# First layer: high and low activations in one 512-column matmul, two drains a tile, the factors B split once on 64 rows, and weight spills issued ahead of two sets of stores

**Profile.** One profiled execution on the slowest core, in us unless ns is written; L12 is line 12 of the kernel. 1 busy time (PEld: TensorE's weight loads), 2 busy tenths in 40 slices (PEclk: granted clock), 3 DMA queues, 4 the chain that ended last, 5 costly groups with the idle time before them and its releaser, 6 DMA issues.

```text
span 736.9 us, 12144 instructions
## 1 busy us (share of the span) xinstructions
PE 721.7 (98%) x4800; PEld 666.0 (90%) x4800; DVE 532.6 (72%) x591; ACT 433.2 (59%) x539; POOL 102.0 (14%) x195
## 2 busy tenths in 40 slices
PE   4999999999999999999999999999999999999998
PEld 4999998888999999888899999888889999988886
DVE  5798789957898997993747968482289699748022
ACT  6486667455598986645326957433358699643210
POOL 5000011131021111140530200000001112001010
PEclk9999999999999999999999999999999999999999
DMA  8997788498489879779999996725547888764532
GB/s 304 403 344 247 289 290 341 142 366 307 160 288 368 295 239 356 264 282 404 379 384 397 304 359 197 268 102 207 196 132 258 312 306 283 261 225 167 190 136 107
DMA packets 61067, 200.12 MB, mean 272 GB/s; under 512 B 7746, under 2 KB 14402, under 8 KB 61010
## 3 DMA queue, kind: packets, MB, share of 16 engines
q1 hardware_dynamic: 43090, 134.24, 51.5%
q0 software_dynamic: 17344, 64.58, 23.8%
q10 hardware_dynamic: 576, 0.52, 0.2%
HBM read 156.84 MB, written 42.47 MB: 270 GB/s over the span
## 4 chain that ended last, share of the span: by engine, by line
PE 91%; DVE 4%; DMA 3%; SPq 1%; ACT 0%; issue 0%
PE bank L1154 28%; PE bank L1155 28%; PE bank L1156 28%; PE bank L1220 4%; DMA w_lo_f<-w_dram 2%; PE bank L1227 2%; DVE w_lo L823 2%; DMA w_lo_f<-mask_dram 1%; DVE lora_b L974 1%; DVE act L891 0%; DVE act L903 0%; DVE val L885 0%; SPq L308 0%; SPq L343 0%; ACT w_hi L554 0%
## 5 line engine op out<-in xcount | busy, mean ns | idle before, releaser
L1154 PE MATMUL bank<-act,w_hi 128*128 128x256 f32 (+1 forms) x1472 | 466.3, 317 | 12.0 <-DVE w_lo L1131 10.5
L1155 PE MATMUL bank<-act,w_hi 128*128 128x256 f32 (+1 forms) x1472 | 465.8, 316 | 0.0
L1156 PE MATMUL bank<-act,w_lo 128*128 128x256 f32 (+1 forms) x1472 | 465.3, 316 | 0.0
L1154 PEld LDWEIGHTS bank<-act,w_hi 128*128 128x128 f32 x1472 | 282.0, 192 | 28.8 <-DVE w_lo L1131 10.5
L1156 PEld LDWEIGHTS bank<-act,w_lo 128*128 128x128 f32 x1472 | 281.9, 191 | 17.8
L1155 PEld LDWEIGHTS bank<-act,w_hi 128*128 128x128 f32 x1472 | 282.1, 192 | 16.0
L823 DVE TENSOR_TENSOR w_lo<-w_lo_f,w_hi 128x1024 fp32r<-128x1024 f32 x147 | 179.0, 1219 | 56.4 <-ACT w_hi L554 56.3
L554 ACT ACTIVATE w_hi<-w_lo_f 128x1024 fp32r<-128x1024 f32 (+1 forms) x149 | 155.2, 1044 | 72.8 <-PE bank L1156 21.2
L551 ACT ACTIVATE val<-bank,bias 128x512 f32<-128x512 f32 x96 | 64.1, 681 | 89.8 <-PE bank L1156 89.7
L870 DVE SCALAR_TENSOR_TENSOR w_lo_f<-w_lo_f,coeff_sb,aux 128x1024 f32<-128x1024 f32 x64 | 81.8, 1278 | 29.7 <-ACT w_lo_f L583 28.0
L554 ACT ACTIVATE act<-val 128x512 fp32r<-128x512 f32 (+1 forms) x120 | 71.3, 600 | 51.6 <-DVE val L962 25.0
(11 more groups left out here) (44 smaller groups left out, 307.1 us busy)
## 6 DMA issues: line engine op xcount, KB each, us to landing
w_lo_f<-w_dram SPq DMA_DIRECT2D x91, 512.0 KB, 6.5
w_lo_f<-mask_dram SPq DMA_DIRECT2D x64, 512.0 KB, 4.3
kept_hi<-w_hi POOLq DMA_DIRECT2D x28, 512.0 KB, 6.3
kept_lo<-w_lo POOLq DMA_DIRECT2D x28, 512.0 KB, 7.7
aux<-w_dram POOLq DMA_DIRECT2D x32, 448.0 KB, 4.8
w_lo<-kept_lo SPq DMA_DIRECT2D x28, 512.0 KB, 3.5
w_hi<-kept_hi SPq DMA_DIRECT2D x28, 512.0 KB, 4.4
lora_b_f<-lb_dram SPq DMA_DIRECT2D x16, 512.0 KB, 7.3
```

What stands on the lines that cost most here:

```text
L1154: nc.tensor.matmul(dst, lhs_hi, moving_hi, start=start, stop=False, skip_group_check=more)
L1155: nc.tensor.matmul(dst, lhs_hi, moving_lo, start=False, stop=False, skip_group_check=more)
L1156: return nc.tensor.matmul(dst, lhs_lo, moving_hi, start=False, stop=stop, skip_group_check=more)
```

**Timings so far.**

- median of 3 runs: 738.73 us (738.38 to 739.17)
- the profiled execution: 738.67 us, its span 736.9 us
- TensorE matmuls busy: 721.7 us, 98% of the span, 4800 matmuls
- TensorE weight loads busy: 666.0 us, 90%
- VectorE busy: 532.6 us, 72%
- ScalarE busy: 433.2 us, 59%
- GpSimd busy: 102.0 us, 14%
- granted TensorE clock: 1.0 of full speed
- moved by DMA: 200.12 MB, 272 GB/s on average

**Reference program.**

```python
x = x + einsum('bsi,boi->bso', x, W0[itok_B_3_7])                     # layer 0
x = x + einsum('bti,oi->bto', x, W1) + b1 \
      + 2 * einsum('btr,bro->bto', einsum('bti,bir->btr', x, A1[ids1]), B1[ids1])
x = x + einsum('bsi,oi->bso', x, W2) + b2 \
      + coeff[:, None, None] * einsum('bsi,bio->bso', x, 2 * mask - 1)
x = x + einsum('bsd,od->bso', x, W3) + b3 \
      + einsum('bsr,bor->bso', einsum('bsd,brd->bsr', x, A3[ids3]), B3[ids3])
```

**Modification.** In layer 0 the high and the low part of one batch's activations, which lie next to each other, become the moving operand of one 512-column matmul with the high weights (`two`); a second one of 256 columns adds the low weights by the high activations to the first half of the bank. A tile therefore takes a pair of banks, one bank a batch, the ring is four pairs, and VectorE drains it with two additions, one for each half (`drain`, `drain_low`). ScalarE makes the high part of a result after both weights of the iteration. The factors B are loaded once on 64 rows for both layers, split once for each layer (two splits a group in place of eight), kept in memory, and brought into their four copies by transfers that repeat the rows. In the first group's last layer the spills of the weights are all issued ahead of the stores of two blocks of the result, whose reloads follow after both.

```diff
--- before.py
+++ after.py
@@ -30,7 +30,7 @@
 
 AHEAD = 2
 
-LORA_B_FROM = (3, 11)
+LORA_B_AT = {3: 8, 1: 9}
 FIRST_UNIT = (0, OWN, OWN + PRODUCTS, 2 * OWN + PRODUCTS)
 LORA_SCALE = {1: 2.0, 3: 1.0}
 
...
-
         lora_h = sb("lora_h", [P, HALVES * N], F32R)
         one = sb("one", [P, P], F32)
         bias = sb("bias", [P, 3 * OT], F32)
         coeff_sb = sb("coeff_sb", [P, BATCHES], F32)
         ids_sb = sb("ids_sb", [1, GROUPS * 3 * QUAD], I32)
         warm = sb("warm", [P, 2], F32)
-        banks = [ctx.enter_context(nc.psum_tensor(f"bank{i}", [P, N], F32)) for i in range(8)]
+        bank_pairs = [ctx.enter_context(nc.psum_tensor(f"bank_pair{i}", [P, 2 * N], F32)) for i in range(4)]
+        banks = [bank_pairs[i // 2][:, i % 2 * N:(i % 2 + 1) * N] for i in range(8)]
 
         kept_hi = [nc.dram_tensor(f"kept_hi{n}", [PRODUCTS, P, UNIT], F32, kind="Internal").ap() for n in range(2)]
         kept_lo = [nc.dram_tensor(f"kept_lo{n}", [PRODUCTS, P, UNIT], F32, kind="Internal").ap() for n in range(2)]
 
-        kept_b = nc.dram_tensor("kept_b", [P, QUAD * D], F32, kind="Internal").ap()
+        kept_b = [nc.dram_tensor(f"kept_b{n}", [2, QUAD * RANK, D], F32, kind="Internal").ap() for n in range(2)]
 
         kept_diag = nc.dram_tensor("kept_diag", [P, OT * P], F32, kind="Internal").ap()
 
...
@@ -247,6 +247,10 @@
 
             return act[s][:, k * 2 * N:(k + 1) * 2 * N].rearrange("p (b h n) -> p b h n", b=PAIR, h=2)[:, :, h, :]
 
+        def both_parts(s, k, b):
+
+            return act[s][:, k * 2 * N + b * 2 * TOKENS:k * 2 * N + (b + 1) * 2 * TOKENS]
+
         def parts(s, k, h):
 
...
@@ -275,6 +279,11 @@
 
             return act_f32[s][:, k * 2 * N:(k + 1) * 2 * N].rearrange("p (b h n) -> p b h n", b=PAIR, h=2)[:, :, 1, :]
 
+        def factors(ap, layer, at):
+
+            n = 2 * at + (0 if layer == 3 else 1)
+            return ap[0:QUAD * RANK, n * D:(n + 1) * D]
+
...
@@ -295,8 +304,12 @@
 
             return (banks[0:4], banks[4:8]) if layer == 1 else (banks[4:8], banks[0:4])
 
-        def own_bank(layer, t):
-            return banks[(t + (4 if layer == 2 else 0)) % 8]
+        def own_bank(t):
+            return banks[(t + 4) % 8]
+
+        def own_pair(t, h):
+
+            return bank_pairs[t % 4][:, :].rearrange("p (b h n) -> p b h n", b=PAIR, h=2)[:, :, h, :]
 
         @block.sync
...
@@ -331,22 +344,29 @@
                     sp.dma_start(lora_a_raw[:, b * KT * RANK:(b + 1) * KT * RANK], pick(table, rows[b])).then_inc(
                         lora_loaded, 16)
 
-            def load_lora_b(g, layer, table):
-                rows = rows_of(g, 1 + layer // 2, table.shape[0])
+            def load_lora_b(g):
+                if g:
+
+                    sp.wait_ge(lora_added, 4 * HT * 2 * g)
+                for layer, table in ((3, lb3), (1, lb1)):
+                    rows = rows_of(g, 1 + layer // 2, table.shape[0])
+                    for b in range(QUAD):
+                        sp.dma_start(factors(lora_b_raw, layer, 0)[b * RANK:(b + 1) * RANK, :],
+                                     pick(table, rows[b])).then_inc(lora_b_loaded, 16)
+
+            def reload_lora_b(g, layer, b):
+
                 if layer == 1:
 
-                    sp.wait_ge(lora_b_kept, 16 * QUAD * (g + 1))
-                elif g:
-
-                    sp.wait_ge(lora_added, 4 * HT * 2 * g)
-                for b in range(QUAD):
-                    sp.dma_start(lora_b_raw[:, b * D:(b + 1) * D], pick(table, rows[b])).then_inc(lora_b_loaded, 16)
-
-            def reload_lora_b(g, b):
-
-                sp.wait_ge(lora_added, 4 * HT * (2 * g + 1))
-                sp.dma_start(lora_b[:, b * D:(b + 1) * D].bitcast(F32), kept_b[:, b * D:(b + 1) * D]).then_inc(
-                    lora_b_ready, 16)
+                    sp.wait_ge(lora_b_kept, 2 * 2 * 16 * (g + 1))
+                else:
+
+                    sp.wait_ge(lora_added, 4 * HT * (2 * g + 1))
+                for h in range(2):
+                    rows = lora_b[h * P // 2:(h + 1) * P // 2, b * D:(b + 1) * D].bitcast(F32)
+                    src = kept_b[layer // 2][h, b * RANK:(b + 1) * RANK, :]
+                    sp.dma_start(rows, src.unsqueeze(0).broadcast_to([P // 2 // RANK, RANK, D])).then_inc(
+                        lora_b_ready, 16)
 
             def load_own(g, i, rows):
                 j, o, b = 1 - i // (OWN // 2), i % (OWN // 2) // PAIR, i % PAIR
...
@@ -403,11 +423,12 @@
                         for o in range(OT):
                             sp.dma_start(val_tile(o, 0), x[o, :, :]).then_inc(x_loaded[o], 16)
                     if i == RAW + 2:
-                        load_lora_b(g, 3, lb3)
+                        load_lora_b(g)
                     if i == OWN // 2 - 4:
                         load_lora_a(g, 1, a1)
-                    if i == OWN // 2 + OT:
-                        load_lora_b(g, 1, lb1)
+                    if i == OWN - 2:
+                        for b in range(QUAD):
+                            reload_lora_b(g, 1, b)
                 for i in range(PRODUCTS):
                     load_shared(g, 1, i, w1)
                     if g and i >= RAW - HI:
...
@@ -419,7 +440,7 @@
                     if i == OWN // 2 - 4:
                         load_lora_a(g, 3, a3)
                     if i % HT == 0 and OT <= i < OT + QUAD * HT:
-                        reload_lora_b(g, (i - OT) // HT)
+                        reload_lora_b(g, 3, (i - OT) // HT)
                 for i in range(PRODUCTS):
                     load_shared(g, 3, i, w3)
                     if g and i >= RAW - HI:
...
@@ -470,15 +491,12 @@
                     w2_loaded[w % AUX], 16)
                 pool.dma_start(aux_slot(w % AUX)[:, P:UNIT], w2[o, :, :]).then_inc(w2_loaded[w % AUX], 16)
 
-            def keep_lora_b(g, b):
-                n = 2 * QUAD * g + b + 1
-                pool.wait_ge(lora_b_top, n)
-                pool.wait_ge(lora_b_lo, n)
-                if g:
-
-                    pool.wait_ge(lora_b_ready, 16 * QUAD * g)
-                pool.dma_start(kept_b[:, b * D:(b + 1) * D], lora_b[:, b * D:(b + 1) * D].bitcast(F32)).then_inc(
-                    lora_b_kept, 16)
+            def keep_lora_b(g):
+                for n, layer in enumerate((3, 1)):
+                    pool.wait_ge(lora_b_lo, 2 * g + n + 1)
...
@@ -513,8 +531,7 @@
             pool.dma_start(aux_slot(0), w2_diag).then_inc(diag_loaded, 16)
             pool.wait_ge(diag_plus, 1)
             pool.dma_start(kept_diag, aux_slot(0)).then_inc(diag_kept, 16)
-            for b in range(QUAD):
-                keep_lora_b(0, b)
+            keep_lora_b(0)
             for i in range(PRODUCTS):
                 if i == AT["A22", 1]:
                     pool.wait_ge(diag_kept, 16)
@@ -522,24 +539,25 @@
                         load_w2(0, w)
                 spill(1, i)
             masked_weights(0, AUX)
-            after = {AT["S1", 0]: (1, 1), AT["S4", 1]: (2, 2), AT["A22", 1]: (1, 2)}
             for i in range(PRODUCTS):
                 spill(3, i)
-                if i in after:
+                if i == AT["S1", 0]:
                     for n in range(HT):
-                        store(0, after[i], n)
-                if i in (AT["S2", 1], AT["A22", 1]):
-                    c = after[AT["S1", 0] if i == AT["S2", 1] else AT["S4", 1]]
+                        store(0, (1, 1), n)
+                if i == AT["S2", 1]:
                     for n in range(HT):
-                        reload(0, c, n)
-            for n in range(HT):
-                reload(0, (1, 2), n)
+                        reload(0, (1, 1), n)
+            for c in FINISHED[1:3]:
+                for n in range(HT):
+                    store(0, c, n)
+            for c in FINISHED[1:3]:
+                for n in range(HT):
+                    reload(0, c, n)
             for n in range(HT):
                 store(0, (2, 1), n)
             for n in range(HT):
                 reload(0, (2, 1), n)
-            for b in range(QUAD):
-                keep_lora_b(1, b)
+            keep_lora_b(1)
             masked_weights(1, 0)
             for c in FINISHED[:3]:
                 for n in range(HT):
...
@@ -652,21 +670,13 @@
                 copy(lora_a[:, :].rearrange("p (k h r) -> p k h r", h=2, r=RANK)[:, :, 0, :],
                      lora_a_raw[:, :].rearrange("p (k r) -> p k r", r=RANK)).then_inc(lora_a_hi, 1)
 
-            def lora_b_part(g, layer, b):
-                n = 2 * QUAD * g + (QUAD if layer == 1 else 0) + b
-                cols = slice(b * D, (b + 1) * D)
-                act_e.wait_ge(lora_b_loaded, 16 * (n - b + QUAD))
-                if n:
-
-                    act_e.wait_ge(lora_b_lo, n)
-                copy(lora_h[P // 2:P, :], lora_b_raw[P // 2:P, cols], LORA_SCALE[layer]).then_inc(lora_b_hi, 1)
-                copy(lora_b[0:P // 2, cols], lora_b_raw[0:P // 2, cols], LORA_SCALE[layer]).then_inc(lora_b_top, 1)
+            def lora_b_part(g, layer):
```

(121 more changed lines are left out.)

**After the run.** New time over old: 1.1011, so slower.

The changed kernel takes 813.32 us (812.36 to 815.4, 4 runs), the kernel before 738.87 us (738.38 to 739.17, 4 runs): the ratio is 1.1011 with an interval from 1.0998 to 1.1024. The prediction was 731.3 us. The profiled span is 811.1 us, 74.2 us longer than before.

The account below looks back on a forecast made before the run. The prediction took TensorE to bound layer 0, with VectorE not binding. It summed -6.7 us for the merged matmuls and -0.7 us to -7.4 us, so 731.3 us, from 728.5 to 734.5.

Parts of the forecast that it names:

- the transfers of the factors B would only get fewer: Loads of B: six of eight splits leave each group and their transfers leave too; the new reloads got no price.
- the wait of 1.0 us: TensorE's wait for the split of the second half's activations: 1.0 us that may go.
- the sum of -6.7 and -0.7 us: Whole kernel: -6.7 us from layer 0's matmuls and a further -0.7 us, together -7.4 us, giving 731.3 us.
- The merged matmul: Layer 0: 0.347 us in place of 0.360 per block of 128 inputs, 512 blocks, 6.7 us saved.
- The second drain: VectorE, first group: period of about 4.85 us per tile, below TensorE's 5.55 us, so VectorE should not bind.
- The path to slower that was named: Change of group: late residual reloads delay splits on VectorE, TensorE stands some 10 us: 742 us; slower at all given 0.05.

**Why the prediction was wrong.**

The main cause of the 74 us is the shape of the new transfers that bring the factors B into their four copies. Each is 256 KB with an outermost dimension of 4 (a repeat with stride zero), and about four of the 16 DMA engines carried them: with only these under way the engines' busy share was 0.26 (4.2 of 16) and the rate 106 GB/s. Eight of them stand on the queue of the weight loads at the end of layer 0, and eight among the mask loads of layer 2. The weight load behind the eight reloads had twelve of its 16 semaphore steps after 6 us and the last four after 25.5 us, and ScalarE began to split its unit then, at 116.00 us. With the same number of transfers, the same bytes, from the same kept region and at the same places, but as plain copies onto 64 partitions (most rows then hold another batch's factor), the kernel took 738.0 us in place of 813.3. With each reload made one copy for all four batches, onto 16 partitions and with an outermost dimension of 16, the busy share was 1.03 and the kernel took 760.6 us; with only the reloads of layer 1 cut so, it took 791.9 us.

What puts these transfers on about four engines is open between two things. The semaphore was stepped five times by a reload with four copies repeated in it, and 16 times by one onto 16 partitions, by a plain copy onto 64 and by those of the kernel before onto 128. But the outermost dimension (4, against 16, 64 and 128) and the repeat with stride zero went together in all of these, and no run tells them apart.

Point by point:

- **That the transfers of the factors B would only get fewer** was the step that failed. The prediction said of the six splits in eight that leave each group, "Their transfers leave too", and gave the new reloads no price. All DMA traffic did shrink, from 200.12 to 194.81 MB. The harm came by how the bytes were carried, not by their number: the eight reloads at the end of layer 0, 2 MB, would take 20 us at the 106 GB/s that were measured with only reloads under way, and took 33 us, with the weight loads behind them running beside them from 94 us on. TensorE needs a unit of weights every 2.83 us (8 pairs of 0.354 us). The kernel before also brought B back in layer 2, but in four copies onto all 128 partitions, and waited only 0.5 us for split weights after the first.
- **That only the pace of TensorE's matmuls and the wait of 1.0 us would change the time**, as the sum of -6.7 and -0.7 us has it, fell with it. TensorE waited 35.0 us at the two ends of layer 0 and 21.9 us in layer 2 for weights whose load had come late; its idle time rose from 15.2 to 75.8 us.
- **The clock**, which the prediction's sum leaves at the full 1.0 of the kernel before, fell after the waits. TensorE was idle from about 101 us and the granted clock was 0.5 from 104.5 to 121.6 us, again for 17.1 us from 503.9 us, and seven times for 3.4 us, once in layer 1 and six times in layer 2, where the short waits were. At 0.5, matmuls of 256 columns followed each other every 0.213 us (12 steps from 238.06 to 240.62 us) in place of 0.120, and a pair took 0.64 us (three from 119.17 to 121.09 us) in place of 0.354. TensorE was busy for 29.6 us of these stretches; by these distances the same work would take an estimated 16.5 us at the full clock, 13.1 us less. In all it was busy 735.3 us, and 718.2 us with plain copies, where the clock does not fall before the last microsecond or so. Against the kernel before, the span of 74.2 us more is 60.6 us more idle and 13.6 us more busy.
- **The merged matmul** saved about 5.5 us in place of 6.7. The forecast of 0.347 us for a pair adds the distance of 512-column matmuls among themselves (0.227 us) and that of 256-column ones (0.120). With plain copies the pairs kept it in the first group (0.346 us) and took 0.354 us in the second, against 0.360 for three matmuls of 256 columns: 256 pairs at either pace save 3.5 and 1.6 us, 5.1 together. With plain copies and three matmuls in place of the pair, the two passes of layer 0 took 3.6 and 1.9 us longer, and the kernel 5.3 us longer by the medians. What sets the pace of a pair is open. In the changed kernel the pairs took 0.354 us nearly throughout.
- **The second drain** was sized right. VectorE's period in layer 0 was 4.68 us (4.85 foreseen, with 0.65 us for the drain, which took 0.61 from start to start), below the 5.66 us that TensorE needs for a tile, and the 1.0 us wait for the second half's activations went.
- **The path to slower that was named**, late reloads of the residual at the change of group, hardly showed: VectorE waited 1.1 us for one of them, at 419 us, and TensorE did not wait between the start of the second group's layer 0 (412 us) and the hole at its end. The order of spills and stores stayed as changed in the run at 738.0 us.
- **Why even plain copies bring no gain.** From the first matmul of a layer to that of the next, layer 0 took 4.2 us less than in the kernel before in the first group (95.9 to 91.7, with the 1.0 us wait in it) and 1.3 us less in the second. But layer 1 of the first group took 2.5 us more, layer 2 took 1.0 and 1.5 us more, and the first matmul came 0.7 us later: the spans are 737.1 and 736.9 us. In layer 1 it is mainly a wait of 2.2 us for the low-rank product's split, in layer 2 waits for weights of 1.9 us together. The 2.2 us go back, in the trace, through busy VectorE to the last weight load of layer 0, which stood behind the 2 MB of reloads and took 9.3 us to land, against a median of 4.4 us in the kernel before. So reloads with a busy share of 1.04 still cost something there. That, and the second drain as another candidate for the same wait, was not tried apart. The wait before the first matmul varied from 9.5 to 11.3 us among the variants, which do the same work up to there, so its 0.7 us say nothing.

**What to carry to other kernels.**

Before a transfer is put in front of others on a queue, ask how many engines will carry it and how many partitions it writes, not only for its bytes: here eight transfers of 256 KB, with a busy share of 0.26, kept the last four of the 16 semaphore steps of the load behind them back for 19 us, with twelve long done. The page of the profile shows it as a low DMA share together with long landing times (0.26 and 25.5 us here), and the times of the single steps show which part is late. A price per instruction that is taken from a stretch where it stands among its own kind may not hold in a mix: here a pair cost the sum of the two prices (0.347 us, measured 0.346) in some stretches and 0.354 us in others, and a gain of 0.013 us a pair is halved by that.

**What the runs showed of the hardware.**

- **Transfers onto few partitions moved less, with the engines fully busy.** Where each reload of B was one copy for all four batches, eight transfers of 256 KB onto 16 partitions each moved 140 GB/s with a busy share of 1.03, and 4 KB pieces of 472 ns; with the kept rows read in another order and in 16 KB pieces it was 131 GB/s, and the kernel took 760.6 us both times. Onto 64 partitions it was 240 GB/s, with a share of 1.04; the loads onto 128 partitions reached 410 GB/s in the kernel before, with a share of 1.03:

```profile
26.00:32.00 6.00, 6.00 (x53) 6.00 (x52) 3.38 (x4) 3.45 (x5) 0.00 (x0) 1.00 1.03 410
```

  The reloads write partitions of the lower and of the upper 64 in turn; no run tried one half alone, and why the rate falls with the partitions is open.
- **A full busy share was not a full rate.** In the changed kernel the DMA share was 1.02 between 96 and 100 us at 233 GB/s: weight loads and reloads ran side by side, and their 4 KB pieces took a median of 294 ns between 94 and 104 us. When the reloads ran alone just before, with a share of 0.26, a piece took 159 ns. Why the pieces of both slow down is open.
- **Short waits cost more than themselves.** With these reloads onto 16 partitions the longest wait after the first weight was 4.3 us, and the granted clock was still 0.5 from 104.2 to 111.0 us, from 247.5 to 254.4 and for 3.4 us from 629.8 us. Matmuls of 256 columns were 0.213 us apart there, in place of 0.120. TensorE was busy for 14.8 us of that, so by the same estimate some 6.5 us were lost beside the waits themselves.
- **Alternating matmuls of 512 and 256 columns ran at two paces** at the full granted clock, 0.346 and 0.354 us a pair, within one execution. The cause is open.
